# Row scatters moved into the expert slot block ahead of five weight gathers, and the next layer's weights loaded half way through it

## The chip, the cores and the metric

The program runs on one core of one Trainium2 chip. The metric is the device time of one execution in microseconds, the median of several runs. A run of the kernel before took 2530.86 us (three runs, 2530.61 to 2532.59).

## The reference

Four layers, each a cross attention and a feed-forward part, act on 2 x 1024 tokens of 256 features. The change lies in the second layer's feed-forward part, a mixture of 8 experts of which each token takes 2. In numpy terms, with everything else left out:

```python
logits = h @ gate_w.T                       # h: normed tokens, 2048 x 256
w, e = top_2(softmax(logits))               # two experts and two weights for each token
for each token n, for j in (0, 1):
    g = gate_proj[e[n, j]]                  # 1024 x 256, and up_proj the same
    y = down_proj[e[n, j]] @ (silu(g @ h[n]) * (up_proj[e[n, j]] @ h[n]))
    out[n] += w[n, j] * y
```

## The kernel before

The 4096 pairs of a token and an expert are sorted by expert into 39 slots of 128 rows in DRAM (`sorted_x`), each slot with rows of one expert. GpSimd scatters the normed rows there with 32 indirect DMAs of 128 rows of 1 KB (`choice_rows` holds the places), and it gathers each slot's weights by indirect DMAs, 2 MB of gate and up (`expert_weights`) and 1 MB of down, into rings of three. The first three slots' six gathers and the 32 scatters stand in a block of their own; when all scatters have landed, the block closes and the block of the slots begins. There SyncE first issues the next layer's weights (4 MB into `weights_a`), then the first three slots' rows, and then in each turn a slot's rows three slots ahead and the store of a finished slot. TensorE turns a slot's rows, multiplies by gate and up (8 blocks) and by down (8 blocks, one block behind), ScalarE does the silu and VectorE the product. GpSimd gathers the weights of slot q + 3 as soon as slot q has used its own.

Of the kernel before, what the change touches and what calls it, by code (L numbers as in the profile page):

```python
# [18 lines left out]
B, S, D = 2, 1024, 256  # L19
KD = D // P  # L20
T = B * S // P
# [7 lines left out]
RING = 3  # L29
# [1101 lines left out]
def router_logits(c, pe, s, weights, E, bank):  # L1131

    for t in range(T):
        for k in range(KD):
            mm = pe.matmul(bank[:, t * E:(t + 1) * E], c.xnT[:, k, t * P:(t + 1) * P], weights[:, k, :],
                           start=(k == 0), stop=(k == KD - 1), skip_group_check=True)
    mm.then_inc(s["logits_ready"], 1)
# [601 lines left out]
def layer1_experts(c, load_next):  # L1739
# [9 lines left out]
    sorted_x, sorted_y = c.sorted_x, c.sorted_y  # L1749
    with ExitStack() as ctx:  # L1750
        t_tok = c.hold
# [10 lines left out]
        at12 = c.sb(ctx, "choice_rows", [P, 2, T], U32)  # L1762
# [6 lines left out]
        def gather_gate_up(pool, q):  # L1769
            pool.indirect_dma_start(wexp[:, q % RING, :], None, c.dram["L1_gate_up"],  # L1770
                                    bass.IndirectOffsetOnAxis(ap=erow[:, q:q + 1], axis=0)).then_inc(c.we_loaded[q % RING], 16)

        def gather_down(pool, q):
            pool.indirect_dma_start(wdown[q % RING], None, c.dram["L1_downs"],
                                    bass.IndirectOffsetOnAxis(ap=erow[:, q:q + 1], axis=0)).then_inc(c.wd_loaded[q % RING], 16)
# [38 lines left out]
        s = Sems(c, "step counted scattered" + ROUTE)  # L1814
# [7 lines left out]
        with c.nc.Block() as block:  # L1822
# [3 lines left out]
            @block.tensor  # L1826
            def _(pe):
                router_logits(c, pe, s, wr, N_E, c.banks[0])
                pe.wait_ge(s["comb_ready"], 1)
                for bank, w in ((1, c.const("before")), (2, c.ones[:, :])):  # L1830
                    for j in range(2):
                        mm = pe.matmul(c.banks[bank][:, 0:T * N_E], w, one_hot[:, j, :], start=(j == 0), stop=(j == 1))
                mm.then_inc(s["counted"], 1)
# [49 lines left out]
        s.close()  # L1883


        s = Sems(c, "scattered")
        with c.nc.Block() as block:
            @block.gpsimd
            def _(pool):
                for q in range(RING):  # L1890
                    gather_gate_up(pool, q)
                pool.wait_ge(c.zero_stored, 16)
                for q in range(RING):
                    gather_down(pool, q)
                for j in range(2):
                    for t in range(T):
                        pool.indirect_dma_start(sorted_x, bass.IndirectOffsetOnAxis(ap=at12[:, j, t:t + 1], axis=0),
                                                t_tok[:, t * D:(t + 1) * D], None).then_inc(s["scattered"], 16)
                pool.wait_ge(s["scattered"], 16 * 2 * T)
        s.close()  # L1900


        s = Sems(c, "x_loaded0 x_loaded1 x_loaded2 x_turned xT_ready y_ready y_evac y_stored0 y_stored1 y_stored2 gate_up_ready "
                    "silu_done h_ready downed gate_pe gate_act gate_dve")
        x_loaded = (s["x_loaded0"], s["x_loaded1"], s["x_loaded2"])
        y_stored = (s["y_stored0"], s["y_stored1"], s["y_stored2"])
# [1 line left out]
        ROUNDS = SLOTS // RING  # L1908
# [16 lines left out]
        def slot_of(ap, q):  # L1925

            v = ap.rearrange("(q p) d -> q p d", p=P)
            return v[q] if isinstance(q, int) else v[bass.ds(q, 1)].rearrange("q p d -> (q p) d")
# [8 lines left out]
        with c.nc.Block() as block:  # L1937
            @block.sync
            def _(sp):
                load_next(c, sp)  # L1940

                def load(q, p):
                    sp.dma_start(xs[:, p, :], slot_of(sorted_x, q)).then_inc(x_loaded[p], 16)

                def store(q, p):
                    sp.wait_ge(s["y_evac"], q + RING + 1)
                    sp.dma_start(slot_of(sorted_y, q), ysb[:, p, :]).then_inc(y_stored[p], 16)

                for p in range(RING):
                    load(p, p)  # L1950
                with sp.Fori(0, ROUNDS - 1) as i:
                    for p in range(RING):
                        q = RING * i + p
                        sp.wait_ge(s["x_turned"], q + 1)
                        load(q + RING, p)
                        store(q, p)
                for p in range(RING):
                    store(SLOTS - RING + p, p)
                for p in range(RING):
                    sp.wait_ge(y_stored[p], 16 * (ROUNDS + 1))  # L1960

            @block.gpsimd
            def _(pool):
                for q in range(RING, SLOTS):
                    pool.wait_ge(s["gate_up_ready"], (q - RING + 1) * EB)
                    gather_gate_up(pool, q)
                    pool.wait_ge(s["downed"], (q - RING + 1) * EB + 4)
                    gather_down(pool, q)
# [1349 lines left out]
def program(nc, dram, out):  # L3318
    with ExitStack() as ctx:
        c = Core(nc, ctx, dram)  # L3320
        c.sorted_x, c.sorted_y = (nc.dram_tensor(n, (SLOTS * SG, D), F32, kind="Internal").ap() for n in ("sorted_x", "sorted_y"))
        c.place_rows = nc.dram_tensor("place_rows_wide", (2 * PAIRS, S), F32, kind="Internal").ap()
        c.out = out.rearrange("b (t p) d -> p (b t) d", p=P)
        phase_setup(c)

        layers = [(layer0_attention, load_l0x), (layer0_experts, load_l0f), (layer1_slots, load_l1x), (layer1_experts, load_l1f),
                  (layer2_attention, load_l2x), (layer2_routed, load_l2f), (layer3_attention, load_l3x), (layer3_quantised, load_l3f)]
        held = ExitStack()
        for n, (layer, _load) in enumerate(layers):
            if layer is layer1_experts:  # L3330
                c.hold = c.sb(held, "normed_again_then_keys", [P, T * D])
            if layer in (layer0_experts, layer1_slots, layer2_routed):
                transpose_xn(c)
            layer(c, layers[n + 1][1] if n + 1 < len(layers) else None)
            if layer is layer2_attention:
                held.close()
# [102 lines left out]
```

## Time and profile before

| what | us |
| --- | --- |
| median of three runs | 2530.86 |
| the profiled execution's own time | 2527.06 |
| its span, first to last instruction | 2525.3 |
| TensorE busy in the span | 1939.4 |
| routing ends (last VectorE instruction starts) | 997.91 |
| first weight gather starts on GpSimd | 999.84 |
| first matmul of the slots starts | 1067.70 |
| last turn of a slot's rows starts | 1497.2 |

Busy times are those of one profiled execution on the one core. The time of a GpSimd DMA_INDIRECT is that of its issue, not of its transfer; the same holds for a DMA on SyncE's queue (SPq). The DMA share is the mean busy share of the core's 16 DMA engines in a stretch. A matmul of float32 shows as two records, so a slot has 64 records of gate and up (line 1984), 16 of down (line 1994) and 2 turns (line 1934), 82 in all.

### The profile page before, as it was taken

How to read it: one execution, taken by the hardware profiler on the slowest of the kernel's cores; microseconds unless marked ns; L12 is line 12 of the kernel's file. 1: busy time of each engine (PE TensorE's matmuls, PEld its weight loads, DVE VectorE, ACT ScalarE, POOL GpSimd, SP SyncE). 2: the span in 40 equal slices, each digit the busy share in tenths (PEclk: the TensorE clock that was granted, in tenths of full speed). 3: DMA queues.
4: the chain of work that ended last, by engine and by line, in shares of the span. 5: the costliest groups of instructions: out<-in, count | busy, mean ns of one | idle time of the engine just before them, and what ended most of it. 6: DMA issues, size and time to landing. Idle time of an engine off the chain costs nothing. (4 is left out here: it accounts for less than half of the span.)

```text
span 2525.3 us, 34541 instructions
## 1 busy us (share of the span) xinstructions
PE 1939.4 (77%) x12096; PEld 1431.6 (57%) x12096; DVE 1284.4 (51%) x2448; ACT 774.5 (31%) x1844; POOL 302.1 (12%) x468
## 2 busy tenths in 40 slices
PE   5698799967999954099999995899850399994635
PEld 3476555543334444099999983788730288883512
DVE  5887222234777664022222225777738535436467
ACT  2466111112333321023323222666610033331343
POOL 0222011110111001411111104012210000000000
PEclk9799799988999976599999997999975699997766
DMA  2100100000000021667877743000000112210100
GB/s 82 63 2 2 38 0 0 0 0 5 1 0 0 1 82 53 238 256 292 312 293 305 301 188 91 12 1 2 1 1 0 55 51 84 76 43 6 35 0 34
DMA packets 48100, 189.81 MB, mean 75 GB/s; under 512 B 5747, under 2 KB 31707, under 8 KB 36844
## 3 DMA queue, kind: packets, MB, share of 16 engines
q0 software_dynamic: 14304, 131.08, 13.7%
q1 hardware_dynamic: 33684, 57.23, 6.5%
q8 instruction: 71, 1.16, 0.2%
q14 instruction: 41, 0.34, 0.0%
HBM read 171.72 MB, written 16.58 MB: 75 GB/s over the span
## 5 line engine op out<-in xcount | busy, mean ns | idle before, releaser
L1984 PEld LDWEIGHTS bank<-weights_b,expert_weights 128*128 128x128 f32 x2496 | 326.5, 193 | 16.0 <-issue 1.5
L1984 PE MATMUL bank<-weights_b,expert_weights 128*128 128x128 f32 x2496 | 331.3, 276 | 1.1 <-ACT weights_b L2015 1.1
L2044 DVE TENSOR_TENSOR weights_b<-weights_b,bank 128x128 f32<-128x128 f32 x312 | 89.5, 287 | 357.5 <-ACT weights_b L2026 354.5
L2026 ACT ACTIVATE weights_b<-bank 128x128 f32<-128x128 f32 x312 | 86.6, 278 | 293.8 <-PE bank L1984 290.4
L1149 PE MATMUL bank<-xn_feat,weights_b 128*128 x320 | 148.4, 607 | 4.1 <-DVEq L1283 4.1
L1994 PE MATMUL bank<-xn_feat,weights_b 128*128 128x256 f32 x416 | 126.5, 386 | 7.9 <-DVE weights_b L2044 7.6
L1173 DVE TENSOR_TENSOR hidden<-silu,bank 128x512 f32<-128x512 f32 x40 | 27.5, 687 | 157.6 <-ACT silu L1167 156.6
L1149 PEld LDWEIGHTS bank<-xn_feat,weights_b 128*128 128x128 f32 x320 | 62.2, 196 | 67.5 <-issue 65.4
L2326 ACT ACTIVATE p_l<-p_l,least_l 128x154 f32<-128x154 f32 x256 | 82.1, 409 | 56.3 <-DVE least_l L2365 56.3
L1416 PE MATMUL bank<-xn_feat,weights_a 128*128 128x512 f32 x192 | 92.5, 605 | 5.7 <-DVE slot_attn L1538 5.7
L267 PE MATMUL bank<-ident,xn_tok 128*128 128x128 f32 x128 | 22.7, 360 | 86.9 <-DVE xn_tok L244 86.9
L1167 ACT ACTIVATE silu<-bank 128x512 f32<-128x512 f32 x40 | 23.9, 598 | 210.0 <-PE bank L1151 172.7
L1159 PE MATMUL bank<-weights_b,hidden 128*128 128x256 f32 x320 | 80.0, 396 | 8.7 <-DVE hidden L1177 8.7
L1770 POOL DMA_INDIRECT expert_weights<-in_L_gate_up,expert_rows x39 | 36.9, 946 | 415.6 <-PE bank L1984 336.4
L2466 PE MATMUL bank<-ident,place_rows 16*128 16x16 f32 x8 | 1.0, 266 | 107.2 <-DVE place_rows L2504 107.2
L2356 DVE TENSOR_TENSOR p_l<-bank,normed_again_then_keys 128x462 f32<-128x462 f32 (+1 forms) x96 | 50.0, 578 | 57.1 <-PE bank L2241 57.1
L1934 PE MATMUL bank<-ident,weights_b 128*128 128x128 f32 x78 | 15.2, 277 | 78.4 <-DMA weights_b<-sorted_x 78.4
L1159 PEld LDWEIGHTS bank<-weights_b,hidden 128*128 128x128 f32 x320 | 59.4, 193 | 26.6 <-issue 19.4
L267 PEld LDWEIGHTS bank<-ident,xn_tok 128*128 128x128 f32 x128 | 21.7, 195 | 87.7 <-DVE xn_tok L244 87.7
L1994 PEld LDWEIGHTS bank<-xn_feat,weights_b 128*128 128x128 f32 x416 | 63.2, 192 | 11.9 <-issue 11.9
L1416 PEld LDWEIGHTS bank<-xn_feat,weights_a 128*128 128x128 f32 x192 | 36.5, 193 | 53.9 <-issue 47.4
L1994 PE MATMUL bank<-weights_b 128*128 128x256 f32 x208 | 63.1, 385 | 2.1 <-DVE weights_b L2044 0.3
(476 smaller groups left out, 4189.5 us busy)
## 6 DMA issues: line engine op xcount, KB each, us to landing
weights_b<-in_L_gates SPq DMA_DIRECT2D x8, 2048.0 KB, 8.0
sorted_x<-weights_b SPq DMA_DIRECT2D x1, 4992.0 KB, 16.2
weights_b<-sorted_x SPq DMA_DIRECT2D x39, 128.0 KB, 8.7
sorted_y<-weights_b SPq DMA_DIRECT2D x39, 128.0 KB, 8.0
weights_a<-place_rows_wide SPq DMA_DIRECT2D x8, 512.0 KB, 3.6
x_tok<-in_x SPq DMA_DIRECT2D x1, 2048.0 KB
out_x<-x_tok SPq DMA_DIRECT2D x4, 512.0 KB, 2.9
consts<-in_consts SPq DMA_DIRECT2D x1, 1344.0 KB
```

What stands on the lines that cost most here:

```text
L267: mm = pe.transpose(c.banks[j][:, q * P:(q + 1) * P], dst[:, t * D + k * P:t * D + (k + 1) * P], c.ident[:, :])
L1149: mm = pe.matmul(c.banks[bank[p]][:, :], w(k), rhs(k), start=(k == 0), stop=(k == KD - 1))
L1159: mm = pe.matmul(c.banks[banks[tt // 2]][:, tt % 2 * D:(tt % 2 + 1) * D], hT[:, tt * P:(tt + 1) * P], wd, start=first and tt % 2 == 0, sto ...
L1173: ins = dve.tensor_tensor(hT[:, p, :], sg[:, p, :], c.banks[UP[p]][:, :], ALU.mult)
L1416: pe.matmul(c.banks[bank][:, :], whh[:, k, cols[i]], sl(k, n), start=(k == 0), stop=False)
L1770: pool.indirect_dma_start(wexp[:, q % RING, :], None, c.dram["L1_gate_up"], bass.IndirectOffsetOnAxis(ap=erow[:, q:q + 1], axis=0)).then_i ...
L1984: mm = pe.matmul(c.banks[m % 4][:, j * SG:(j + 1) * SG], w[:, o:o + P], xsT[:, p, k, :], start=(k == 0), stop=(k == KD - 1), skip_group_ch ...
L1994: pe.matmul(c.banks[YB_[p]][:, 0:D], hT[:, m % 4, :], wdown[p][:, m * D:(m + 1) * D], start=(m == 0), stop=(m == EB - 1)).then_inc(s["down ...
L2026: act.activation(sg[:, m % 4, :], c.banks[m % 4][:, 0:SG], ACT.Silu).then_inc(s["silu_done"], 1)
L2044: dve.tensor_tensor(hT[:, m % 4, :], sg[:, m % 4, :], c.banks[m % 4][:, SG:2 * SG], ALU.mult).then_inc(s["h_ready"], 1)
L2326: e = act.activation(v, v, ACT.Exp, bias=least[:, t % 2, n:n + 1])
L2356: dve.tensor_tensor(heads(p[:, t % RING, :, :], e, js), score_bank(t, g, e)[:, 0:len(js) * M].rearrange("p (j n) -> p j n", n=M), mb[:, t ...
```

## The change

The block of the scatters is gone; its six gathers and 32 scatters are issued by GpSimd at the head of the block of the slots. The first slot's gate and up gather stays ahead of the scatters, the five others stand behind them. SyncE waits in the same block until all scatters have landed before it loads the first rows. Its loop over 12 rounds is split in two, and the next layer's weights are issued between the sixth round and the seventh.

```diff
-        s = Sems(c, "scattered")
-        with c.nc.Block() as block:
-            @block.gpsimd
-            def _(pool):
-                for q in range(RING):
-                    gather_gate_up(pool, q)
-                pool.wait_ge(c.zero_stored, 16)
-                for q in range(RING):
-                    gather_down(pool, q)
-                for j in range(2):
-                    for t in range(T):
-                        pool.indirect_dma_start(sorted_x, bass.IndirectOffsetOnAxis(ap=at12[:, j, t:t + 1], axis=0),
-                                                t_tok[:, t * D:(t + 1) * D], None).then_inc(s["scattered"], 16)
-                pool.wait_ge(s["scattered"], 16 * 2 * T)
-        s.close()
...
             @block.sync
             def _(sp):
-                load_next(c, sp)
-
...
+                sp.wait_ge(s["scattered"], 16 * 2 * T)
                 for p in range(RING):
                     load(p, p)
-                with sp.Fori(0, ROUNDS - 1) as i:
-                    for p in range(RING):
-                        q = RING * i + p
-                        sp.wait_ge(s["x_turned"], q + 1)
-                        load(q + RING, p)
-                        store(q, p)
+
+                def rounds(first, last):
+                    with sp.Fori(first, last) as i:
+                        for p in range(RING):
+                            q = RING * i + p
+                            sp.wait_ge(s["x_turned"], q + 1)
+                            load(q + RING, p)
+                            store(q, p)
+
+                rounds(0, ROUNDS // 2)
+                load_next(c, sp)
+                rounds(ROUNDS // 2, ROUNDS - 1)
...
             @block.gpsimd
             def _(pool):
+                gather_gate_up(pool, 0)
+                pool.wait_ge(c.zero_stored, 16)
+                for j in range(2):
+                    for t in range(T):
+                        pool.indirect_dma_start(sorted_x, bass.IndirectOffsetOnAxis(ap=at12[:, j, t:t + 1], axis=0),
+                                                t_tok[:, t * D:(t + 1) * D], None).then_inc(s["scattered"], 16)
+                gather_down(pool, 0)
+                for q in range(1, RING):
+                    gather_gate_up(pool, q)
+                    gather_down(pool, q)
                 for q in range(RING, SLOTS):
```

## Rows read from the trace of the kernel before

**Rows 1.** Timeline, 985 to 1100 us: start, duration, engine, line, operation, idle before.

```profile
999.84 1.21 POOL L1770 DMA_INDIRECT expert_weights<-in_L_gate_up,expert_rows  x1 [78.60 <-PEq L1887]
...
1007.57 1.01 POOL L1897 DMA_INDIRECT sorted_x<-normed_again_then_keys,choice_rows  x1 [0.30 <-issue]
...
1047.18 0.97 POOL L1897 DMA_INDIRECT sorted_x<-normed_again_then_keys,choice_rows  x1 [0.30 <-issue]
1053.95 0.38 SPq L83 DMA_DIRECT2D weights_a<-in_L_WqT  x1
...
1067.70 0.66 PE L1934 MATMUL bank<-ident,weights_b 128*128 128x128 f32 x2 [78.40 <-DMA weights_b<-sorted_x]
```

**Rows 2.** Windows: stretch, length, busy and count by engine, PEclk, DMA share, GB/s.

```profile
1048.00:1066.00 18.00, 0.00 (x0) 0.00 (x0) 0.00 (x0) 0.00 (x0) 0.15 (x1) 0.50 0.64 233
...
1120.00:1230.00 110.00, 107.58 (x802) 101.58 (x801) 25.41 (x86) 33.57 (x101) 16.93 (x19) 1.00 0.80 306
```

**Rows 3.** Line 1943, the rows of a slot: time from issue to landing.

```profile
DMA to landing us min/median/max: 6.8/8.7/9.9
```

More of the change, by code:

```diff
@@ L1883, in layer1_experts @@
         s.close()
-        s = Sems(c, "scattered")
-        with c.nc.Block() as block:
-            @block.gpsimd
-            def _(pool):
-                for q in range(RING):
-                    gather_gate_up(pool, q)
-                pool.wait_ge(c.zero_stored, 16)
-                for q in range(RING):
-                    gather_down(pool, q)
-                for j in range(2):
-                    for t in range(T):
-                        pool.indirect_dma_start(sorted_x, bass.IndirectOffsetOnAxis(ap=at12[:, j, t:t + 1], axis=0),
-                                                t_tok[:, t * D:(t + 1) * D], None).then_inc(s["scattered"], 16)
-                pool.wait_ge(s["scattered"], 16 * 2 * T)
-        s.close()
-        s = Sems(c, "x_loaded0 x_loaded1 x_loaded2 x_turned xT_ready y_ready y_evac y_stored0 y_stored1 y_stored2 gate_up_ready "
+        s = Sems(c, "scattered x_loaded0 x_loaded1 x_loaded2 x_turned xT_ready y_ready y_evac y_stored0 y_stored1 y_stored2 gate_up_ready "
                     "silu_done h_ready downed gate_pe gate_act gate_dve")
```

## The prediction

> Between 1000 and 1068 us TensorE does nothing: GpSimd issues six gathers and 32 scatters, the block closes, and the first matmul waits for the first slot's rows, which were issued behind the 4 MB of the next layer's weights [rows 1]. From there TensorE sets the pace: it is busy 107.6 of 110 us, 802 records at 82 a slot are 11.2 us a slot, and the DMA engines are 80% busy [rows 2]. So the head of the stage lies on the path, and the loop has DMA time to spare.
>
> Scatters are issued 1.28 us apart ((1047.18 - 1007.57) / 31). Five gathers at 1.25 us no longer stand ahead of them: the last scatter is issued 6.2 us earlier, at about 1042. From there to the landing I estimate 2 us; the rest of the 5.8 us to SyncE's first issue is the close of the block, some 3.5 us, and goes. SyncE then issues the rows at about 1044.3. They have no 4 MB ahead of them, but share the engines with 7 MB of gathers, so I take the upper end of their landing times, 9.5 us [rows 3]. The first matmul starts near 1053.8 instead of 1067.7: 13.9 us won. The first slot's down and the second slot's gate and up, 3 MB issued at 1042, land in time at some 300 GB/s.
>
> Half way the 4 MB take back something only if they are not hidden. They are some 13 us of DMA work; gathers run more than two slots, 22 us, ahead, and land in about 9. I count 0.5 us lost.
>
> The strongest way to a slower kernel: the second and third slots' weights, no longer loaded ahead, hold TensorE, the rows land late, and the 4 MB stall the loop by 13 us more, some 5 us over the gain, which gives 2536 us.
>
> Sum: 2530.9 - 13.9 + 0.5 = 2517.5 us. The range is 2509 to 2524: the low end has rows that land in 3 us, the high end a half of the 4 MB on the path. Chances: faster 0.88, within 0.2% 0.06, slower 0.06.

## The result and the profile after

The changed kernel took 2521.69 us in the median of six runs (2515.94 to 2522.43); beside it the kernel before took 2531.26 us (six runs, 2527.84 to 2533.53). The ratio is 0.9956, with a 95% interval of 0.9942 to 0.9969: faster by 9.6 us, 0.44%.

The profiled execution of the changed kernel spans 2520.3 us, only 5.0 us less than the 2525.3 of before. Code that the change does not touch accounts for the rest: the routing ends at 1000.37 us instead of 997.91, and from the first matmul behind the slots (the next layer's values, starting at 1509.38 instead of 1516.94) to the end it takes 1010.9 us instead of 1008.4. In the four other kernels that were profiled below these two parts took 997.6 to 999.7 us and 1010.2 to 1012.5 us, with the same code; they differ from one execution to the next. So the stage itself is read from the end of the routing on.

| from the traces, us | before | after |
| --- | --- | --- |
| end of routing to the first matmul of the slots | 69.79 | 50.38 |
| start of the first to start of the last matmuls of the slots | 445.10 | 454.48 |
| last matmuls' start to the next stage's first | 4.14 | 4.15 |
| sum | 519.03 | 509.01 |

The rows behind the table, of the kernel before:

```profile
1512.80 0.67 PE L1994 MATMUL bank<-weights_b 128*128 128x256 f32 x2 [0.35 <-DVE weights_b L2044]
1516.94 9.79 PE L2132 MATMUL bank<-weights_a,ctx_feat 128*128 128x512 f32 x16 [3.47 <-PEq L103]
```

and of the changed kernel:

```profile
1000.37 0.18 DVE L1878 CAST expert_rows<-slot_experts 128x39 uint32<-128x39 f32 x1
...
1505.23 0.67 PE L1992 MATMUL bank<-weights_b 128*128 128x256 f32 x2 [0.35 <-DVE weights_b L2042]
1509.38 9.71 PE L2130 MATMUL bank<-weights_a,ctx_feat 128*128 128x512 f32 x16 [3.47 <-PEq L103]
```

The head of the stage (from the end of the routing to the first matmul of the slots) won 19.4 us, and the loop (from there to the last matmuls of the slots) lost 9.4 us: 10.0 us in all, beside the 9.6 of the medians.

The head, from the timeline of the changed kernel (start, duration, engine, line, operation, and in brackets the idle time before it and what ended it):

```profile
1002.30 1.21 POOL L1770 DMA_INDIRECT expert_weights<-in_L_gate_up,expert_rows  x1 [78.59 <-POOLq L103]
1003.82 1.02 POOL L1956 DMA_INDIRECT sorted_x<-normed_again_then_keys,choice_rows  x1 [0.30 <-issue]
...
1043.38 0.97 POOL L1956 DMA_INDIRECT sorted_x<-normed_again_then_keys,choice_rows  x1 [0.30 <-issue]
1044.65 0.98 POOL L1774 DMA_INDIRECT xn_feat<-in_L_downs,expert_rows  x1 [0.30 <-issue]
1045.80 6.15 SPq L1924 DMA_DIRECT2D weights_b<-sorted_x  x4
1045.94 0.97 POOL L1770 DMA_INDIRECT expert_weights<-in_L_gate_up,expert_rows  x1 [0.30 <-issue]
...
1050.75 0.66 PE L1917 MATMUL bank<-ident,weights_b 128*128 128x128 f32 x2 [58.98 <-DMA weights_b<-sorted_x]
```

A row with x4 runs from the start of its first issue to the end of its fourth. The fourth, the rows of slot 3, waits until slot 0's rows are turned, so its length is no time of an issue: the four issues themselves took 0.35 to 0.71 us each here.

These lines answer to [rows 1], and the 19.4 us come apart in three steps:

- The last scatter's issue ends 43.98 us behind the end of the routing (1044.35 - 1000.37) instead of 50.24 (1048.15 - 997.91): 6.3 us for the five gathers that no longer stand ahead.
- From there to SyncE's first issue it is 1.45 us instead of 5.80: 4.35 us. The 1.45 us hold the landing of the last scatter; the rest went with the end of one block and the start of the next.
- From SyncE's first issue to the first matmul it is 4.95 us instead of 13.75: 8.8 us. The 4 MB no longer stand ahead of the rows, but gathers now run beside them; the third experiment takes the two apart.

The loop. On SyncE's own queue (SPq), where a duration is the time that the issue took:

```profile
1260.32 0.35 SPq L1928 DMA_DIRECT2D sorted_y<-weights_b  x1
1260.89 0.45 SPq L83 DMA_DIRECT2D weights_a<-in_L_WqT  x1
1261.39 0.49 SPq L83 DMA_DIRECT2D weights_a<-in_L_WkT  x1
1261.92 0.52 SPq L83 DMA_DIRECT2D weights_a<-in_L_WvT  x1
1262.48 0.48 SPq L83 DMA_DIRECT2D weights_a<-in_L_WoutT  x1
1263.31 17.04 SPq L1924 DMA_DIRECT2D weights_b<-sorted_x  x1
1280.61 0.88 SPq L1928 DMA_DIRECT2D sorted_y<-weights_b  x1
```

and on TensorE, the timeline of the same stretch:

```profile
1287.34 0.60 PE L1992 MATMUL bank<-weights_b 128*128 128x256 f32 x2
1295.12 0.66 PE L1917 MATMUL bank<-ident,weights_b 128*128 128x128 f32 x2 [7.19 <-DMA weights_b<-sorted_x]
1295.57 1.92 PE L1982 MATMUL bank<-weights_b,expert_weights 128*128 128x128 f32 x8
1297.28 1.06 PE L1992 MATMUL bank<-weights_b 128*128 128x256 f32 x2
```

The issue that took 17.0 us is that of the rows of slot 21, directly behind the four loads of 1 MB. They landed 31.7 us after SyncE came to them, against a median of 8.5 us over the 26 of 39 loads of rows whose landing the trace shows; TensorE wanted them 24.6 us after, and waited 7.2 us. For the landing of the slots' rows, which answers to [rows 3], the trace now says:

```profile
DMA to landing us min/median/max: 4.8/8.5/31.7
```

The windows (stretch, its length, then busy us and count of PE, PEld, DVE, ACT and POOL, granted clock, DMA share, GB/s) show the steady loop, which is as it was in [rows 2], and then the stretch of the 4 MB:

```profile
1120.00:1230.00 110.00, 107.12 (x796) 100.99 (x795) 25.85 (x87) 33.97 (x100) 18.73 (x20) 1.00 0.79 298
...
1250.00:1260.00 10.00, 10.00 (x79) 9.59 (x79) 2.00 (x7) 4.03 (x10) 1.19 (x2) 1.00 0.83 321
1260.00:1264.00 4.00, 3.56 (x27) 3.25 (x26) 1.02 (x4) 0.83 (x3) 0.69 (x1) 1.00 0.86 332
1264.00:1295.00 31.00, 23.57 (x175) 21.93 (x173) 5.85 (x20) 6.33 (x22) 3.75 (x4) 0.96 1.02 411
1295.00:1300.00 5.00, 4.88 (x22) 4.71 (x23) 0.29 (x1) 1.16 (x4) 0.00 (x0) 0.54 0.10 33
```

The DMA engines were full for 31 us (a share of 1.02 at 411 GB/s). In the 5 us after the pause the granted clock was 0.54, near the lower of TensorE's two levels (1.2 and 2.4 GHz): the first eight gate and up records took 1.92 us where later ones take 1.05. The loop grew by 9.4 us. Of these 7.2 are the wait; 5 us at 0.54 of the clock are 2.3 us less than 5 us at full clock, which is my estimate for the other 2.2. Undisturbed loops of this kernel differ by over 1 us among themselves (444.1 to 445.4 us in the traces below), so the second part is known to about 1 us.

Two readings were open. Either the rows were late because they stood behind the 4 MB in SyncE's own queue, or because the DMA engines were full, on whatever queue the 4 MB came. And it was open whether the loop's loss comes from the 4 MB at all, or from the weights of the second and third slot that are no longer loaded ahead.

### The profile page after: what moved, and what is told of

Its sections match the earlier page's. It is cut to its first block and busy times, and to the rows that moved or that the text cites. A ratio compares the mean times of both kernels' runs of the same rounds, so it can differ in the third digit from the quotient of the medians.

```text
span 2520.3 us, 34513 instructions
## 1 busy us (share of the span) xinstructions
PE 1947.3 (77%) x12092; PEld 1441.2 (57%) x12096; DVE 1284.6 (51%) x2448; ACT 774.3 (31%) x1844; POOL 301.1 (12%) x468
## 5 line engine op out<-in xcount | busy, mean ns | idle before, releaser
L1159 PEld LDWEIGHTS bank<-weights_b,hidden 128*128 128x128 f32 x320 | 61.3, 200 | 27.1 <-issue 19.3
## 6 DMA issues: line engine op xcount, KB each, us to landing
sorted_x<-weights_b SPq DMA_DIRECT2D x1, 4992.0 KB, 16.2
```

The lines of the kernel that those rows point to most:

```text
L1159: mm = pe.matmul(c.banks[banks[tt // 2]][:, tt % 2 * D:(tt % 2 + 1) * D], hT[:, tt * P:(tt + 1) * P], wd, start=first and tt % 2 == 0, sto ...
```

## Experiments

All four ran on the same chip beside the kernel before, which took 2530.8 us there (median of 20 runs, 2526.8 to 2534.4). The changed kernel was not timed again with them; its 2521.7 us were measured beside a kernel before of 2531.3.

### The 4 MB ahead of the scatters

```diff
                     sp.wait_ge(s["y_evac"], q + RING + 1)
                     sp.dma_start(slot_of(sorted_y, q), ysb[:, p, :]).then_inc(y_stored[p], 16)
 
+                load_next(c, sp)
                 sp.wait_ge(s["scattered"], 16 * 2 * T)
...
-                rounds(0, ROUNDS // 2)
-                load_next(c, sp)
-                rounds(ROUNDS // 2, ROUNDS - 1)
+                rounds(0, ROUNDS - 1)
```

> The changed kernel, with the 4 MB of the next layer's weights issued by SyncE at the head of the slots' block, ahead of its wait for the scatters, and not half way. Theory: the 4 MB half way cost 7.2 us of waiting for the slots' rows and some 2 us of slower matmuls behind that pause, and ahead of the scatters, where the DMA engines were 27 to 67% busy, they cost nothing. Then the loop shrinks from 454.5 us to 445.1, as in the kernel before, the first matmul stays 50.4 us behind the end of the routing, and the median is some 9.4 us under the changed kernel's 2521.7, at 2512. Rival: the loop is longer because the second and third slots' weights come late; then the loop stays at 454 us and the time at 2521.7. Second rival: the early 4 MB slow the scatters; then the first matmul is later by up to 10 us.

It took 2510.51 us (median of five, 2505.93 to 2512.29), ratio 0.9916 (0.9902 to 0.9929). From its trace: the first matmul comes 50.5 us behind the end of the routing, and the loop takes 444.9 us. Timeline of its head:

```profile
999.36 0.38 SPq L83 DMA_DIRECT2D weights_a<-in_L_WqT  x1
...
1043.71 6.21 SPq L1924 DMA_DIRECT2D weights_b<-sorted_x  x4
...
1048.72 0.66 PE L1917 MATMUL bank<-ident,weights_b 128*128 128x128 f32 x2 [59.08 <-DMA weights_b<-sorted_x]
```

Windows of its head:

```profile
1006.00:1018.00 12.00, 0.00 (x0) 0.00 (x0) 0.00 (x0) 0.00 (x0) 9.26 (x10) 0.50 1.01 392
1018.00:1030.00 12.00, 0.00 (x0) 0.00 (x0) 0.00 (x0) 0.00 (x0) 8.95 (x11) 0.50 0.53 193
1030.00:1042.00 12.00, 0.00 (x0) 0.00 (x0) 0.00 (x0) 0.00 (x0) 9.26 (x10) 0.50 0.30 109
```

Both rivals fall. The second and third slots' gate and up weights land 10.9 and 16.2 us after their issue and hold nobody, and the loop is back at its old length: the 4 MB half way were its whole loss. Ahead of the scatters they are free: the engines are full until about 1018 us (a share of 1.01), but the scatters go on being issued 1.28 us apart, as before, and the share is down to 0.30 when the last ones are issued. The median is 11.2 us under the changed kernel's, where the traces' stage is 9.5 us shorter.

### The 4 MB ahead of the rows, as in the kernel before

```diff
                 sp.wait_ge(s["scattered"], 16 * 2 * T)
+                load_next(c, sp)
                 for p in range(RING):
                     load(p, p)
...
-                rounds(0, ROUNDS // 2)
-                load_next(c, sp)
-                rounds(ROUNDS // 2, ROUNDS - 1)
+                rounds(0, ROUNDS - 1)
```

> The changed kernel, with the 4 MB issued between SyncE's wait for the scatters and its first loads of rows, the order of the kernel before. Theory: the head gives back the 8.8 us that the rows then wait behind the 4 MB (first matmul 59.2 us behind the end of the routing, not 50.4), the loop gives back 9.4 us, and the time is 2521.1, the same as the changed kernel. Rival: 4 MB and the 7 MB of gathers meet at the head, the rows come some 10 us later still, and the time is 2530.

It took 2536.94 us (median of ten, 2535.16 to 2539.01), ratio 1.0024 (1.0014 to 1.0033): slower than the kernel before. My expectation missed by 16 us, and the rival's 2530 came nearer: the two loads met at the head, and it cost more than the rival said. Timeline of its head:

```profile
1043.01 0.38 SPq L83 DMA_DIRECT2D weights_a<-in_L_WqT  x1
1043.15 0.97 POOL L1770 DMA_INDIRECT expert_weights<-in_L_gate_up,expert_rows  x1 [0.30 <-issue]
...
1045.47 29.37 SPq L1924 DMA_DIRECT2D weights_b<-sorted_x  x4
...
1073.63 0.66 PE L1917 MATMUL bank<-ident,weights_b 128*128 128x128 f32 x2 [84.67 <-DMA weights_b<-sorted_x]
```

and the window in which it waits:

```profile
1050.00:1073.00 23.00, 0.00 (x0) 0.00 (x0) 0.00 (x0) 0.00 (x0) 0.00 (x0) 0.50 1.02 408
```

The first matmul comes 76.1 us behind the end of the routing, 25.7 us later than in the changed kernel; the loop is the undisturbed one (444.1 us). In the kernel before, the gathers of 9 MB were over when the 4 MB were issued, and it was 13.75 us from SyncE's first issue to the first matmul. Here it is 30.6 us: 4 MB on SyncE's queue and 7 MB of gathers on GpSimd's share full engines, 11 MB at 408 GB/s are 27 us, and the rows stand behind all of the 4 MB. Of the 29.37 us in the row with x4, the issue of the first slot's rows took 21.4, against 4.8 in the kernel before; the rest is two short issues and the fourth issue's wait for the first turn.

### The move half way alone

```diff
             @block.sync
             def _(sp):
-                load_next(c, sp)
-
...
-                with sp.Fori(0, ROUNDS - 1) as i:
...
+                rounds(0, ROUNDS // 2)
+                load_next(c, sp)
+                rounds(ROUNDS // 2, ROUNDS - 1)
```

This is against the kernel before; its block of scatters is left as it was.

> The kernel before with one part of the change alone: its block of scatters stays, six gathers ahead, and only the 4 MB are moved half way through the slots. Theory: 8.8 us won at the head and 9.4 us lost at the loop's middle, so 2531.9, the same as the kernel before within its spread; TensorE waits about 7 us once for the rows of slot 21. Rival: the pause half way comes from the merged head; then there is none here, and the time is 2522.

It took 2527.54 us (median of ten, 2525.04 to 2529.09), ratio 0.9989 (0.9980 to 0.9998): faster by 3.3 us. That lies between my figure of 2531.9 and the rival's 2522, 4.4 and 5.5 us away, so the time alone does not decide; the trace does. From its timelines of SyncE's queue and of TensorE:

```profile
1054.27 3.44 SPq L1941 DMA_DIRECT2D weights_b<-sorted_x  x4
1056.50 0.66 PE L1934 MATMUL bank<-ident,weights_b 128*128 128x128 f32 x2 [66.86 <-DMA weights_b<-sorted_x]
...
1300.05 0.66 PE L1934 MATMUL bank<-ident,weights_b 128*128 128x128 f32 x2 [7.21 <-DMA weights_b<-sorted_x]
```

The same pause, 7.21 us, stands in the loop without the merged head, and the loop takes 453.5 us: the rival falls, and the 4 MB half way cost 8.4 us here against 9.4 in the changed kernel. The block's close is unchanged, 5.80 us from the last scatter's issue to SyncE's first.

At the head the rows land on empty engines: 2.2 us from SyncE's first issue to the first matmul instead of 13.75, so 11.5 us are won and 8.4 lost. So the 4 MB ahead of the rows cost 11.5 us in the kernel before. The changed kernel won 8.8 of them, because its rows share the engines with the gathers: 4.95 us instead of 2.2.

### The 4 MB half way on ScalarE's queue

```diff
# SyncE
-                rounds(0, ROUNDS // 2)
-                load_next(c, sp)
-                rounds(ROUNDS // 2, ROUNDS - 1)
+                rounds(0, ROUNDS - 1)
...
# ScalarE
-                every_slot(act, slot)
+                with act.Fori(0, ROUNDS // 2) as i:
+                    for p in range(RING):
+                        slot(i, p)
+                load_next(c, act)
+                with act.Fori(ROUNDS // 2, ROUNDS - 1) as i:
+                    for p in range(RING):
+                        slot(i, p)
+                for p in range(RING):
+                    slot(ROUNDS - 1, p)
```

> The changed kernel, with the same 4 MB half way but issued by ScalarE, on its own DMA queue, behind the silu of slot 17; SyncE's queue holds rows and stores alone. Theory: the rows were late because they stood behind the 4 MB in SyncE's queue; with a queue of their own they land in 10 to 14 us, TensorE does not wait for rows, and only ScalarE's four issues, some 2 us, may show: 2513 to 2515. Rival: the DMA engines are full there (0.98 to 1.13 busy between 1264 and 1295 us), whatever the queue; then rows or weights are still late by about 7 us and the time stays near 2521.7.

It took 2507.71 us (median of four, 2506.68 to 2511.63), ratio 0.9907 (0.9892 to 0.9922). The loop takes 445.4 us, and no record of TensorE waits for rows there. Timeline:

```profile
1257.25 0.44 ACTq L83 DMA_DIRECT2D weights_a<-in_L_WqT  x1
...
1258.76 0.79 ACTq L83 DMA_DIRECT2D weights_a<-in_L_WoutT  x1
...
1260.57 0.34 SPq L1924 DMA_DIRECT2D weights_b<-sorted_x  x1
...
1287.55 0.38 PE L1917 MATMUL bank<-ident,weights_b 128*128 128x128 f32 x2
```

Window of the same 31 us as above:

```profile
1264.00:1295.00 31.00, 30.19 (x226) 28.44 (x225) 7.55 (x26) 8.51 (x28) 5.62 (x6) 1.00 1.02 409
```

And the landing of the slots' rows, over the kernel (again 26 of the 39 loads; the 13.3 us are those of slot 21):

```profile
DMA to landing us min/median/max: 4.9/8.7/13.3
```

The engines are just as full (1.02 at 409 GB/s), but the rows take 0.34 us to issue and at most 13.3 us to land, and TensorE is busy for 30.19 of the 31 us where it had 23.57. So full engines alone hold nobody here; the place behind the 4 MB in SyncE's queue did. The 31.7 us of the changed kernel are 17.0 us in which the issue of the rows did not get through and 14.7 us from there to their landing. What each cost alone the runs don't tell: both belong to that queue, and both went with it.

## Why the prediction was right, and where it was not

The main cause of the measured outcome is the head of the stage, where TensorE waited for the first slot's rows: 69.8 us from the end of the routing to the first matmul became 50.4, a gain of 19.4 us. The last scatter was issued 6.3 us earlier, SyncE's first issue followed it 4.35 us sooner, and the rows came 8.8 us sooner behind that. The moved load of 4 MB gave 9.4 us of it back half way through the slots, where TensorE waited 7.2 us for the rows of slot 21 and then ran at a lower clock (0.54 granted over 5 us). What is left is 10.0 us in the traces and 9.6 us in the medians.

The forecast was 2517.5 us in a range of 2509 to 2524, which holds the measured 2521.7. That it does is partly luck: of its two terms both were mis-sized, the gain by 5.5 us too little and the loss by 8.9 us too little, and the errors offset each other. With the measured loss and the forecast gain the sum would have been 2526.4 us, outside the range. The range's low end was also named too low: with rows that land in 3 us the sum gives 2511, not 2509.

- *TensorE is idle at the head and sets the pace in the loop, so the head lies on the path.* Right. With the load issued ahead of the scatters the loop took 444.9 us, beside the 445.1 of before, and the whole gain of the head (19.3 us there) reached the end: that kernel took 2510.5 us against 2530.8.
- *The last scatter is issued 6.2 us earlier.* Right: 6.3 us. The scatters are issued by GpSimd 1.28 us apart, and that sets their pace: 4 MB loaded beside the first of them did not change it.
- *The close of the block goes, 3.5 us.* Near: 4.35 us. The landing of the last scatter was taken as 2 us, and all of landing and wait is 1.45 us. With the block of the scatters left in place the stretch from the last scatter's issue to SyncE's first stayed at 5.80 us.
- *The rows land in 9.5 us.* Too long: from SyncE's first issue to the first matmul it was 4.95 us. The 9.5 came from the upper end of the loop's landing times, where 3 MB of gathers for each slot keep the engines 80% busy. At the head the first slot's rows were issued when only one of the gathers behind the scatters, of 1 MB, had been issued. The 4.6 us between 9.5 and 4.95 are most of the 5.5 by which the head's gain of 13.9 us fell short of 19.4. With the 4 MB moved half way and the block of scatters left as it was, no gather ran beside the rows and the same stretch took 2.2 us, so the gathers do cost the rows 2.7 us, but far less than the 9.5 allowed for.
- *The first slots' weights land in time.* Right: 5.6 to 17.2 us after their issue, with no wait of TensorE for any.
- *"I count 0.5 us lost" for the 4 MB half way.* This step failed; it was 9.4 us. The 4 MB were set against how far the gathers run ahead, two slots, and the gathers did come in time. But SyncE's own transfers, the slots' rows, stand in the same queue behind the 4 MB. They are asked for 24.6 us ahead, which was enough for their usual 8.5 us, and they took 31.7 us. The engines were full from 1264 to 1295 us and moved 12.7 MB, of which 4.8 MB were SyncE's: at that share, 155 GB/s, the 4 MB alone are 27 us, where the forecast had 13. What showed that the place in the queue did it was the same load half way from ScalarE's queue: the engines as full, the rows of slot 21 there in 13.3 us, no wait of TensorE for rows, and 2507.7 us.
- *The way to a slower kernel* named this stall together with late weights. The stall came, the late weights did not.

The Trainium skill, in "DMA: Bandwidth & Descriptors", section "Queues, rings and completion order", says that each DMA engine takes turns between the queues that have work for it, a packet at a time, and takes the descriptors of one queue in order. Both the loop's stall and its absence with ScalarE's queue agree. In the changed kernel SyncE's queue moved 5.0 MB beside the gathers' 9.4 MB in the 42 us from 1258 us, so it was served at their side, and the rows still came behind its 4 MB. With the load on ScalarE's queue the rows of slot 21 had landed at 1273.9 us, and 1.5 of the 4 MB moved after that.

The same page, in the section "Issuing engines are not separate DMA queues", says that issuing DMAs from several engines saves only the issue time on the sequencer. The trace agrees that the bandwidth was the same (411 and 409 GB/s). But the four issues themselves cost SyncE 2 us, and moving them to ScalarE took 9.1 us from the loop (454.5 to 445.4 us); the issue of rows that followed them took 0.34 us instead of 17.0. Here the measurement decides: the saving was larger than the moved issues, and it lay in what stood behind them.

The first part of the change, the scatters in the slots' block, needs the second, the moved load. With both parts at the old place the time was 2530.8 us; the load half way alone gave 2527.5; the scatters in the slots' block with the load still ahead of the rows gave 2536.9; both together gave 2521.7. Five gathers behind the scatters put 7 MB beside whatever SyncE loads then, and 4 MB ahead of the rows cost 25.7 us there, where they cost 11.5 with all gathers ahead of the scatters.

## What to carry to other kernels

Before a large load is moved to where "the DMA engines have time to spare", ask what the same engine issues next on the same queue, and compare how early that is asked for with the time of the load at its share of the engines; the lead of transfers on other queues says nothing of it. Issue such a load from a queue with nothing urgent behind it, or in a stretch where the issue of other work, not bandwidth, sets the pace: here both beat the place half way on SyncE's queue, by 11 to 14 us in the medians and 9 to 9.5 us of the stage in the traces. And a gain at the head of this stage passed to its end in full, where TensorE set the pace all through the loop.

## What the runs showed of the hardware that was not expected

- The issue of rows on SyncE's queue, which usually takes 0.34 us, was long directly behind four loads of 1 MB: 4.8 us with no gathers beside them, 17.0 us beside the loop's gathers and 21.4 us beside 7 MB of gathers. The four issues of 1 MB themselves took 0.4 to 0.9 us each. Why the fifth waits, the runs don't show.
- A wait of 7.2 us cost 9.4 us of loop, with a granted clock of 0.54 in the 5 us behind it; with the load alone moved the same wait cost 8.4 us.
- Engines at a share of 1.02 for 31 us held nobody while the 4 MB came on ScalarE's queue: the gathers of gate and up took 8.5 to 12.2 us from issue to landing there, against a median of 8.7 us in the kernel before.
